# Four step tables in place of one walk: each engine's own order through the turns of an attention layer

## Chip, cores and metric

One core of one Trainium2 chip. The metric is device time in microseconds (us) of one execution of the whole program; lower is better. Measured differences under about 0.5% can't be told from none here.

## The reference, cut to what matters

Four residual layers on x of 2 x 512 x 512, each behind a layernorm: a one-head attention, a ternary feed-forward layer, a 32-head attention with 8 key/value heads, and the same feed-forward layer again. The change lies in the third.

```python
x = x + _L0_attn_a_ref(_layernorm(x), Wqkv, bqkv, Wo, bo)
x = x + _L0_ffn_ref(_layernorm(x), w_gate, w_up, w_down)
x = x + _L0_attn_b_ref(_layernorm(x), wq, wk, wv, wo)      # the layer of the change
x = x + _L0_ffn_ref(_layernorm(x), w_gate, w_up, w_down)

# _L0_attn_b_ref, for each of 2 sequences (here cut to its steps; 256-token constants follow the input)
q = rope(x @ wq.T)                     # 32 heads of 128
k = rope(x @ wk.T); v = x @ wv.T       # 8 heads, each serves 4 q heads
scores = (q @ k.T) / sqrt(128) * scale # scale: 0.5 / 1.5 / 1 by key, for query rows from 107 on
probs = softmax(scores + causal)
out = (probs @ v) @ wo.T
```

## The kernel before, in words

Everything is fp32 split in two fp32r parts: a rounded `_hi` part (ScalarE copies it) and the rest, `_lo` (VectorE or GpSimd subtracts). A product is three matmuls: `s_lo*m_hi`, `s_hi*m_lo`, `s_hi*m_hi` (lines 1066 to 1068).

The third layer is 16 **units** `u = 2g + b`: group g (one key/value head with its 4 query heads) times sequence b. A unit has four query tiles k = 0 to 3 of 128 rows and four heads h. Units run as a software pipeline: while unit u does scores, the key, value and query projections of unit u+1 and the last value products of unit u-1 are mixed in. A step is (name, d, argument), d = 1 for the next unit, -1 for the last one, 0 for this one:

- `s (k,h)`: PE multiplies q by k into bank 3 or 4 (width 128(k+1)). VectorE: for k = 0 first the row scale (L1014), then the reciprocal of the sum of the head before (`sums`, L1044), then a custom instruction that adds the causal mask, writes `prob` and reduces `nmax` (L1020). ScalarE: `normalize` of the head before (L661, waits for that reciprocal), then the exponential of this head with its sum (L708).
- `t (k,kt)`: PE transposes key tile kt of the four probabilities of tile k (L1300, needs all four normalised), ScalarE copies `pt_hi` (L717), VectorE subtracts `pt_lo` (L1028).
- `pv (k,kt)`: PE multiplies by v with `pt_hi` twice (L1074) and `pt_lo` once (L1077). With kt = k the tile is complete: ScalarE `o_hi` (L720), VectorE `o_lo` (L1032).
- `y k`: output projection, 8 matmuls with `o_hi` (L1074), 4 with `o_lo` (L1077); VectorE adds it to x (L1038).
- `kv`, `kv_out`, `kt`: key and value projection, rope and v split (L689, L970 to L975), transpose of k (L1275) and its split: ScalarE L694 and L695, VectorE L979 to L987, of which the last lets `k_done` go, for which PE's `q (2,0)` waits.
- `q (h,half)`, `q_out h`: query projection, its rope on VectorE (L996 to L998) and GpSimd (L506), then `qT_hi` on ScalarE (L699), `qT_lo` on GpSimd (L512).
- `w j`: split of weight piece j of the next group, ScalarE L551, GpSimd L442. `gu`: the same for the feed-forward layer, in the last unit. `ln`: the layernorm for the last layer, mixed into the last unit: stages a (statistics), b (centre), t (transposes, L1086), c (`xn_hi` L557, `xn_lo` L777).

The order is written by hand. `unit_order` builds one list of steps: the 16 scores, behind each the `fill` of that place, and turns and value products at fixed distances. `walk` runs that list on every engine, and each engine does its part of a step. So the four engines pass the steps in the same order; only ScalarE has two exceptions, `early=((2,2),(3,2))`, where it takes a turn ahead of the fill. Engines meet through semaphores alone, and each executes in order: what waits holds all that is behind it.

```python
for k in range(TB):
    for h in range(GH):
        order.append(("s", 0, (k, h)))
        if (k, h) in early:
            order.append(("t", *turn_at[(k, h)]))
        order += fill[(k, h)]
```

Of the kernel before, what the change touches and what calls it, by code (L numbers as in the profile page):

```python
# [54 lines left out]
def build(nc, x_in, weights, bqkv, bo, rope_q, rope_k, masks, out):  # L55
    with ExitStack() as ctx:
# [235 lines left out]
        def unit_order(b, first, last, group_first, group_last, early=()):  # L292
            fill = {
                (0, 0): [("q_out", 0, 3), ("kv", 1, 0)],
                (0, 1): [("kv", 1, 1)],
                (0, 2): [("y", -1, 2)],
                (0, 3): [("kv", 1, 2), ("kv_out", 1, 0)],
                (1, 0): [("kv", 1, 3)],
                (1, 1): [("q", 1, (0, 0))],
                (1, 2): [("q", 1, (0, 1)), ("kv_out", 1, 1)],  # L300
                (1, 3): [("y", -1, 3)],
                (2, 0): [("q", 1, (1, 0)), ("kt", 1, 0), ("q_out", 1, 0)],
                (2, 1): [("q", 1, (1, 1))],
                (2, 2): [("q", 1, (2, 0))],
                (2, 3): [("q", 1, (2, 1))],
                (3, 0): [("y", 0, 0), ("q_out", 1, 1)],
                (3, 1): [("y", 0, 1)],
                (3, 2): [("q", 1, (3, 0)), ("q_out", 1, 2)],
                (3, 3): [("q", 1, (3, 1))],
            }  # L310
            if b == 0:
                if not group_first:
                    for i, at in enumerate(((1, 3), (2, 0), (2, 1), (2, 2))):
                        fill[at].append(("w", 0, 6 + i))
                if not group_last:
                    fill[(2, 3)].append(("w", 2, 0))
                    fill[(3, 1)].append(("w", 2, 1))
            elif not group_last:
                for i in range(4):
                    fill[(0, i)].append(("w", 1, 2 + i))  # L320


            turn_at, use_at = {}, {}
            for back in (-1, 0):
                for tile in range(TB):
                    for kt in range(tile + 1):
                        at = 4 * TB * back + GH * (tile + 1) + kt + 1
                        for when, table in ((at, turn_at), (at + 1, use_at)):
                            if 0 <= when < 4 * TB:
                                table[divmod(when, GH)] = (back, (tile, kt))  # L330
            if last:

                fill[(0, 0)].append(("gu", 0, 0))
                for at, stages in (((0, 1), "a0"), ((0, 2), "a1 b0"), ((1, 0), "t0 b1 a2"),
# [4 lines left out]
                    fill[at] += [("ln", 0, (w[0], 3, int(w[1]))) for w in stages.split()]  # L339
            order = []  # L340
            for k in range(TB):
                for h in range(GH):
                    order.append(("s", 0, (k, h)))
                    if (k, h) in early:
                        order.append(("t", *turn_at[(k, h)]))
                    order += fill[(k, h)]
                    if (k, h) in use_at:
                        order.append(("pv", *use_at[(k, h)]))
                    if (k, h) in turn_at and (k, h) not in early:
                        order.append(("t", *turn_at[(k, h)]))  # L350
            keep = []
            for what, d, arg in order:
                if d == -1 and first:
                    continue
                if d == 1 and last and what != "w":
                    continue
                keep.append((what, d, arg))
            return keep
# [16 lines left out]
        def walk(eng, run, early=()):  # L375
# [56 lines left out]
        def _(pool):  # L432
# [99 lines left out]
            walk(pool, run)  # L532
# [5 lines left out]
        def _(act):  # L538
# [125 lines left out]
            def run(what, g, b, arg, flags):  # L664
# [741 lines left out]
```

## Time and profile before

| what | us |
|---|---|
| median of 3 runs | 1257.47 |
| lowest and highest | 1255.64, 1260.42 |
| span of the profiled execution | 1256.6 |
| third layer's 16 units | about 284 to 1072 |
| one group of two units, middle | 99.6 |

The page gives the span, from the first to the last instruction; the profiled execution's own time is that span and a little around it, and the span lies 0.9 below the median of the runs, inside their scatter of 4.8. PE is busy 94% of the span, and a matmul of 512 columns is shown with some 390 ns though the next one starts 227 to 230 ns after it, so a small gap between two starts shows as no idle time at all. Units are counted from 0; unit 5 (group 2, b = 1) runs from 522.98 to 573.41.

### The profile page before, as it was taken

Reading aid. Unit: us, or ns where it says so; the run is one execution under the profiler, and the core shown is the slowest. Engines: PE = TensorE matmul, PEld = TensorE weight load, DVE = VectorE, ACT = ScalarE, POOL = GpSimd, SP = SyncE. Lnnn points to the kernel's source line nnn. Section 1 sums busy time; section 2 is a strip of 40 time slices with the busy share of each in tenths; the row PEclk is TensorE's granted clock in tenths of the full one; section 3 lists DMA queues with packets and bytes.
Section 4 is the critical chain, followed back from the end, with each engine's and each line's share of the span. In section 5 each row is a group of like instructions: output and inputs, shape, how many; then the busy total and the mean of one; then the engine's idle time right before and its main releaser. Section 6 shows DMA issues by size and latency. Waiting matters only on the chain.

```text
span 1256.6 us, 19381 instructions
## 1 busy us (share of the span) xinstructions
PE 1180.7 (94%) x5976; PEld 966.8 (77%) x5976; DVE 842.6 (67%) x2055; ACT 661.9 (53%) x1490; POOL 455.1 (36%) x366
## 2 busy tenths in 40 slices
PE   5879999978999999999999999999999987999997
PEld 4658887867878878778878788788887865788886
DVE  6576665886576666676675766766757666676654
ACT  3634434235656655665755665666665665434321
POOL 5114445452333422531532532432343330144423
PEclk9989999998999999999999999999999999999999
DMA  5002212010100200200110110110110010021101
GB/s 205 9 9 76 75 58 70 23 34 1 51 1 18 59 9 8 54 22 0 50 33 0 50 33 0 42 42 0 33 50 0 18 42 1 25 64 62 58 9 59
DMA packets 24666, 45.76 MB, mean 36 GB/s; under 512 B 2864, under 2 KB 2864, under 8 KB 24624
## 3 DMA queue, kind: packets, MB, share of 16 engines
q1 hardware_dynamic: 22752, 41.43, 11.1%
q10 hardware_dynamic: 1872, 3.80, 0.8%
q8 instruction: 22, 0.36, 0.1%
q14 instruction: 20, 0.16, 0.0%
HBM read 43.12 MB, written 2.10 MB: 36 GB/s over the span
## 4 chain that ended last, share of the span: by engine, by line
PE 64%; DVE 18%; ACT 8%; issue 7%; POOL 2%; DMA 1%; ACTq 0%; DVEq 0%; POOLq 0%
PE bank L1066 13%; PE bank L1068 13%; PE bank L1067 13%; PE bank L1074 10%; PE bank L1077 6%; PE bank L1300 4%; DVE pt_lo L1028 2%; ACT prob L708 2%; DVE rq_sin L997 2%; DVE rq_sin L998 1%; PE bank L1215 1%; PE bank L1213 1%; DVE prob L1020 1%; DVE rq_cos L996 1%; POOL f_val L461 1%
## 5 line engine op out<-in xcount | busy, mean ns | idle before, releaser
L661 ACT ACTIVATE prob<-prob,rec 128x128 f32<-128x128 f32 (+3 forms) x256 | 144.1, 563 | 260.6 <-DVE rec L1044 258.9
L506 POOL TENSOR_TENSOR rq_cos<-rq_cos,rq_sin 128x512 f32<-128x512 f32 x64 | 84.0, 1313 | 297.4 <-DVE rq_sin L998 297.4
L1028 DVE TENSOR_TENSOR pt_lo<-bank,pt_hi 128x512 fp32r<-128x512 f32 x160 | 110.3, 689 | 112.6 <-ACT pt_hi L717 111.5
L461 POOL TENSOR_TENSOR f_val<-f_val,f_sgn 128x512 f32<-128x512 f32 x60 | 83.0, 1384 | 182.1 <-DVE f_val L884 182.1
L1066 PE MATMUL bank<-xn_hi,wgu_lo 128*128 128x512 f32 x352 | 142.0, 403 | 3.0 <-DVE xn_lo L777 2.9
L708 ACT ACTIVATE prob<-prob,nmax 128x128 f32<-128x128 f32 (+3 forms) x256 | 141.1, 551 | 2.9 <-DVE nmax L1020 2.9
L1067 PE MATMUL bank<-xn_lo,wgu_hi 128*128 128x512 f32 x352 | 141.3, 401 | 0.0
L1068 PE MATMUL bank<-xn_hi,wgu_hi 128*128 128x512 f32 x352 | 141.1, 401 | 0.0
L512 POOL TENSOR_TENSOR qT_lo<-rq_cos,qT_hi 128x512 fp32r<-128x512 f32 x60 | 77.5, 1291 | 141.5 <-ACT qT_hi L699 141.5
L717 ACT ACTIVATE pt_hi<-bank 128x512 fp32r<-128x512 f32 x160 | 94.1, 588 | 41.3 <-PE bank L1300 40.6
L1066 PE MATMUL bank<-xn_hi,wq_lo 128*128 128x512 f32 x256 | 102.5, 401 | 6.8 <-DVE k_lo L987 4.9
L1020 DVE CUSTOM_DVE_ANT_0 prob<-bank,tab_m 128x256 f32<-128x256 f32 (+2 forms) x192 | 103.5, 539 | 0.0
L1074 PE MATMUL bank<-wo_lo,o_hi 128*128 128x512 f32 x256 | 100.7, 393 | 2.2 <-ACT o_hi L720 1.4
L1068 PE MATMUL bank<-xn_hi,wq_hi 128*128 128x512 f32 x256 | 101.4, 396 | 0.0
L1067 PE MATMUL bank<-xn_lo,wq_hi 128*128 128x512 f32 x256 | 101.4, 396 | 0.0
L1066 PE MATMUL bank<-k_hi,qT_lo 128*128 128x256 f32 (+2 forms) x256 | 97.4, 380 | 3.6 <-DVE nmax L1020 3.6
L1074 PE MATMUL bank<-wo_hi,o_hi 128*128 128x512 f32 x256 | 100.0, 391 | 0.0
L1300 PE MATMUL bank<-ident,prob 128*128 128x128 f32 x640 | 95.9, 272 | 0.6 <-ACT prob L661 0.6
L1300 PEld LDWEIGHTS bank<-ident,prob 128*128 128x128 f32 x640 | 79.0, 140 | 17.6 <-ACT prob L661 1.1
L619 ACT ACTIVATE f_abs<-f_z 128x512 f32<-128x512 f32 x44 | 27.8, 632 | 110.8 <-DVE f_z L910 110.8
L1068 PE MATMUL bank<-k_hi,qT_hi 128*128 128x256 f32 (+2 forms) x256 | 83.0, 324 | 0.0
L1067 PE MATMUL bank<-k_lo,qT_hi 128*128 128x256 f32 (+2 forms) x256 | 82.9, 324 | 0.0
(149 smaller groups left out, 3002.7 us busy)
## 6 DMA issues: line engine op xcount, KB each, us to landing
raw<-weights SPq DMA_DIRECT2D x150, 256.0 KB, 2.6
x<-x ACTq DMA_DIRECT2D x8, 256.0 KB, 6.8
out<-x SPq DMA_DIRECT2D x8, 256.0 KB, 2.0
tab_q<-rope_q ACTq DMA_DIRECT2D x1, 512.0 KB, 7.7
tab_k<-rope_k ACTq DMA_DIRECT2D x1, 512.0 KB, 8.5
tab_m<-masks ACTq DMA_DIRECT2D x1, 384.0 KB, 9.0
a_bo<-bo ACTq DMA_DIRECT2D x1, 256.0 KB, 6.9
a_bias<-bqkv ACTq DMA_DIRECT2D x1, 1.5 KB, 6.6
```

The source lines that it names most:

```text
L461: pool.tensor_tensor(f_val[:, slot, :], f_val[:, slot, :], f_sgn[:, slot, :], ALU.mult)\
L506: pool.tensor_tensor(rq_cos[:, h % 2, :], rq_cos[:, h % 2, :], rq_sin[:, h % 2, :], ALU.add).then_inc(q_sum, 1)
L661: act.activation(prob[k % 2][:, h, 0:w], prob[k % 2][:, h, 0:w], ACT.Copy, scale=rec[:, k, h:h + 1]).then_inc(norm_done, 1)
L708: act.activation(prob[k % 2][:, h, 0:w], prob[k % 2][:, h, 0:w], ACT.Exp, bias=nmax[:, k, h:h + 1], scale=-1.0, accum_out=esum[:, k, h:h + ...
L717: act.activation(pt_hi[:, par, :], bank[5 + par][:], ACT.Copy).then_inc(pth_done, 1)
L1020: dve.tensor_tensor_reduce(p_out, src, causal[:, 512 - w:512], -SCALE, -LOWEST, ALU.add, ALU.min, nmax[:, k, h:h + 1]).then_inc(min_done, 1)
L1028: dve.tensor_tensor(pt_lo[:, par, :], bank[5 + par][:], pt_hi[:, par, :].bitcast(F32), ALU.subtract).then_inc(ptl_done, 1)
L1066: pe.matmul(out_ap, s_lo, m_hi, start=start and i == 0, stop=False)
L1067: pe.matmul(out_ap, s_hi, m_lo, start=False, stop=False)
L1068: r = pe.matmul(out_ap, s_hi, m_hi, start=False, stop=stop and i == n - 1)
L1074: pe.matmul(out_ap, a, b, start=start and i == 0, stop=False)
L1300: r = pe.transpose(bank[5 + par][:, P * h:P * h + P], prob[k % 2][:, h, P * kt:P * kt + P], ident[:])
```

## The change

`unit_order` no longer builds the order; it only filters a table that it is handed. There are four tables, `PE_UNIT`, `POOL_UNIT`, `ACT_UNIT` and `DVE_UNIT`, each a full list of the steps that its engine has in a unit, and `walk` takes the engine's table. Two parts of `s` become steps of their own: `norm (k,h)` on ScalarE (the normalisation of the head before) and `scale (0,h)` on VectorE (the row scale), and the tables place them freely. No instruction is added or removed; the data, buffers, semaphores and counts stay. For PE and GpSimd the table spells out the order they had. `FIRST_UNIT` and `LAST_TURN` stay as they are.

```diff
-        def unit_order(b, first, last, group_first, group_last, early=()):
-            fill = {
-                (0, 0): [("q_out", 0, 3), ("kv", 1, 0)],
...
+        def unit_order(table, b, first, last, group_first, group_last):
+            order = []
+            for what, d, arg in table:
+                if (d == -1 or (what, arg) == ("norm", (0, 0))) and first:
+                    continue
...
+        ACT_UNIT = [
+            ("w", 1, 2), ("gu", 0, 0), ("q_out", 0, 3), ("norm", 0, (0, 0)), ("s", 0, (0, 0)),
+            ("pv", -1, (2, 2)), ("w", 1, 3), ("s", 0, (0, 1)), ("t", -1, (3, 0)), ("w", 1, 4),
...
+        DVE_UNIT = [
+            ("scale", 0, (0, 0)), ("s", 0, (0, 0)), ("ln", 0, ("a", 3, 0)), ("scale", 0, (0, 1)),
+            ("q_out", 0, 3), ("s", 0, (0, 1)), ("scale", 0, (0, 2)), ("pv", -1, (2, 2)), ("t", -1, (3, 0)),
...
-            walk(pool, run)
+            walk(pool, run, POOL_UNIT)
...
+                elif what == "norm":
+                    k, h = arg
+                    normalize(16 * u + GH * k + h - 1, k if h else (k - 1) % TB, (h - 1) % GH)
                 elif what == "s":
                     k, h = arg
                     c = 16 * u + GH * k + h
-                    if not (flags[0] and k == 0 and h == 0):
-                        normalize(c - 1, k if h else (k - 1) % TB, (h - 1) % GH)
...
-            walk(act, run, early=((2, 2), (3, 2)))
+            walk(act, run, ACT_UNIT)
...
+                elif what == "scale":
+                    h = arg[1]
+                    dve.wait_ge(s_done, 16 * u + h + 1)
+                    dve.tensor_tensor(prob[0][:, h, 0:P], bank[3 + h % 2][:, 0:P], rowscale, ALU.mult)\
+                       .then_inc(s_scaled, 1)
...
-            walk(dve, run)
+            walk(dve, run, DVE_UNIT)
...
-            walk(pe, run)
+            walk(pe, run, PE_UNIT)
```

Three places of the new order. Lines are 6 to 11 higher in the changed kernel (normalise L661 is L667, exponential L708 is L715, `pt_hi` L717 is L724, `qT_hi` L699 is L705, weight split L551 is L557, k copies L694 and L695 are L700 and L701). REGISTER_ALU and ISA rows only prepare a wait.

ScalarE, a middle unit with b = 1, heads (0,1) and (0,2), before:

```order
L661 ACTIVATE prob_107<-prob_107,rec 128x128
L707 REGISTER_ALU
L708 ACTIVATE prob_107,esum<-prob_107,nmax 128x128
L52 REGISTER_ALU
L551 ACTIVATE wq_hi<-raw 128x512
L716 REGISTER_ALU
L717 ACTIVATE pt_hi<-bank 128x512
```

and in the changed kernel:

```order
L52 REGISTER_ALU
L557 ACTIVATE wq_hi<-raw 128x512
L714 REGISTER_ALU
L715 ACTIVATE prob_107,esum<-prob_107,nmax 128x128
L723 REGISTER_ALU
L724 ACTIVATE pt_hi<-bank 128x512
L52 REGISTER_ALU
L557 ACTIVATE wq_hi<-raw 128x512
L723 REGISTER_ALU
L724 ACTIVATE pt_hi<-bank 128x512
L667 ACTIVATE prob_107<-prob_107,rec 128x128
```

Before, the turn `t (3,0)` (`pt_hi`) stands behind normalise (0,1), the exponential and a weight split. Now it and the next turn stand ahead of normalise (0,1), and one weight split comes between them.

ScalarE, the same unit, third score tile (`prob_107` holds tiles 0 and 2, `prob_114` tiles 1 and 3), before:

```order
L661 ACTIVATE prob_114<-prob_114,rec 128x256
L707 REGISTER_ALU
L708 ACTIVATE prob_107,esum<-prob_107,nmax 128x384
L693 REGISTER_ALU
L694 ACTIVATE k_hi<-bank 128x128
L695 ACTIVATE k_hi<-bank 128x384
L698 ISA
L699 ACTIVATE qT_hi<-rq_cos 128x512
L661 ACTIVATE prob_107<-prob_107,rec 128x384
```

and in the changed kernel:

```order
L699 REGISTER_ALU
L700 ACTIVATE k_hi<-bank 128x128
L701 ACTIVATE k_hi<-bank 128x384
L714 REGISTER_ALU
L715 ACTIVATE prob_107,esum<-prob_107,nmax 128x384
L704 ISA
L705 ACTIVATE qT_hi<-rq_cos 128x512
L667 ACTIVATE prob_114<-prob_114,rec 128x256
L723 REGISTER_ALU
L724 ACTIVATE pt_hi<-bank 128x512
```

The two k copies moved ahead of exponential (2,0); the normalisation of head (1,3) (L667 on `prob_114`), which the turn `t (1,0)` on PE needs, moved behind that exponential and behind `qT_hi`. `pt_hi` of that turn moved ahead of exponential (2,1).

VectorE, the same unit, from the query rope `q (2,1)` on, before (L996 to L998 rope, L1032 `o_lo`, L1044 and L1020 the score step (3,0)), and then in the changed kernel (L1055 and L1031 the score step, L1003 to L1005 rope, L1043 `o_lo`):

```order
L996 TENSOR_TENSOR rq_cos<-bank,tab_q 128x512
L997 TENSOR_TENSOR rq_sin<-bank,tab_q 64x512
L998 TENSOR_TENSOR rq_sin<-bank,tab_q 64x512
L1032 TENSOR_TENSOR o_lo<-bank,o_hi 128x512
L1044 RECIPROCAL rec<-esum 128x1
L1020 ISA prob_114,nmax<-bank,tab_m 128x512
L1020 ISA nmax 128x1
```

```order
L1055 RECIPROCAL rec<-esum 128x1
L1031 ISA prob_114,nmax<-bank,tab_m 128x512
L1031 ISA nmax 128x1
L1003 TENSOR_TENSOR rq_cos<-bank,tab_q 128x512
L1004 TENSOR_TENSOR rq_sin<-bank,tab_q 64x512
L1005 TENSOR_TENSOR rq_sin<-bank,tab_q 64x512
L1043 TENSOR_TENSOR o_lo<-bank,o_hi 128x512
```

The score step (3,0) moved ahead of the rope and of `o_lo` of tile 1, for which the last four matmuls of `y 1` wait.

## Rows read from the trace of the kernel before

**Rows 1.** Page, section 1: busy us (share of the span) x instructions
```profile
PE 1180.7 (94%) x5976; PEld 966.8 (77%) x5976; DVE 842.6 (67%) x2055; ACT 661.9 (53%) x1490; POOL 455.1 (36%) x366
```

**Rows 2.** Waits of PE, 400 to 1000 us: total us, times, longest
```profile
PE bank L1077 <- DVE pt_lo L1028: 5.7, 12, 0.7
PE bank L1074 <- ACT pt_hi L717: 5.4, 12, 0.6
PE bank L1066 <- DVE k_lo L987: 3.6, 12, 0.3
```

**Rows 3.** Timeline, unit 5, first score tile: start, duration, engine, [idle before]
```profile
529.03 0.74 DVE L1020 CUSTOM_DVE_ANT_0 prob<-prob,tab_m 128x128 f32<-128x128 f32 x1
...
530.00 1.07 PE L1077 MATMUL bank<-wo_hi,o_lo 128*128 128x512 f32 x4
...
530.74 0.57 ACT L717 ACTIVATE pt_hi<-bank 128x512 fp32r<-128x512 f32 x1
...
531.37 0.50 PE L1074 MATMUL bank<-pt_hi,v_lo 128*128 128x512 f32 x1 [0.29 <-ACT pt_hi L717]
...
532.35 0.27 DVE L1020 CUSTOM_DVE_ANT_0 prob<-prob,tab_m 128x128 f32<-128x128 f32 x1
...
532.43 0.60 PE L1300 MATMUL bank<-ident,prob 128*128 128x128 f32 x4
...
537.62 0.41 PE L1074 MATMUL bank<-pt_hi,v_lo 128*128 128x512 f32 x1
...
538.64 0.60 PE L1300 MATMUL bank<-ident,prob 128*128 128x128 f32 x4
```

**Rows 4.** Timeline, unit 5, third score tile
```profile
549.44 0.60 PE L1275 MATMUL bank<-ident,xn_tmp 128*128 128x128 f32 x4
...
549.78 0.62 ACT L708 ACTIVATE prob<-prob,nmax 128x384 f32<-128x384 f32 x1
...
550.40 0.26 ACT L694 ACTIVATE k_hi<-bank 128x128 fp32r<-128x128 f32 x1
...
551.07 0.29 DVE L979 TENSOR_TENSOR k_tmp<-bank,tab_m 128x128 f32<-128x128 f32 x1 [1.32 <-ACT k_hi L695]
...
551.79 0.60 PE L1300 MATMUL bank<-ident,prob 128*128 128x128 f32 x4
...
553.20 0.47 PE L1066 MATMUL bank<-xn_hi,wq_lo 128*128 128x512 f32 x1 [0.29 <-DVE k_lo L987]
...
555.63 0.69 DVE L1028 TENSOR_TENSOR pt_lo<-bank,pt_hi 128x512 fp32r<-128x512 f32 x1
...
556.38 0.50 PE L1077 MATMUL bank<-pt_lo,v_hi 128*128 128x512 f32 x1 [0.73 <-DVE pt_lo L1028]
```

**Rows 5.** Timeline, unit 5, second value product and output projection
```profile
561.42 0.69 DVE L1032 TENSOR_TENSOR o_lo<-bank,o_hi 128x512 fp32r<-128x512 f32 x1
...
565.68 1.07 PE L1077 MATMUL bank<-wo_hi,o_lo 128*128 128x512 f32 x4
```

**Rows 6.** Waits of PE in the last unit, 1021 to 1072 us
```profile
PE bank L1074 <- ACT pt_hi L717: 4.4, 6, 2.0
...
PE bank L1077 <- DVE pt_lo L1028: 2.3, 4, 0.8
...
PE bank L1086 <- DVE xn_lo L777: 2.1, 2, 1.1
```

**Rows 7.** Timeline, last unit, two of its matmuls
```profile
1026.88 0.50 PE L1074 MATMUL bank<-wo_lo,o_hi 128*128 128x512 f32 x1 [1.40 <-ACT o_hi L720]
...
1050.90 0.50 PE L1074 MATMUL bank<-pt_hi,v_lo 128*128 128x512 f32 x1 [1.99 <-ACT pt_hi L717]
```

**Rows 8.** Timeline, unit 0, its first exponential
```profile
279.36 1.28 ACT L708 ACT_TABLE_LOAD   x1
...
281.77 0.40 ACT L708 ACTIVATE prob<-prob,nmax 128x128 f32<-128x128 f32 x1 [1.12 <-DVE nmax L1020]
...
284.25 0.55 PE L1066 MATMUL bank<-k_hi,qT_lo 128*128 128x256 f32 x1 [1.78 <-DVE nmax L1020]
```

More of the change, by code:

```diff
@@ L286, in _ @@
             sp.wait_ge(stored, 16 * NT)
-        def unit_order(b, first, last, group_first, group_last, early=()):
-            fill = {
-                (0, 0): [("q_out", 0, 3), ("kv", 1, 0)],
[L295 to L334, printed above, removed]
[4 rows of a table removed]
-                    fill[at] += [("ln", 0, (w[0], 3, int(w[1]))) for w in stages.split()]
-            order = []
[L341 to L353, printed above, removed]
-                    continue
-                if d == 1 and last and what != "w":
-                    continue
-                keep.append((what, d, arg))
-            return keep
@@ new lines, in unit_order @@
+        def unit_order(table, b, first, last, group_first, group_last):
+            order = []
+            for what, d, arg in table:
+                if (d == -1 or (what, arg) == ("norm", (0, 0))) and first:
+                    continue
+                if what == "w":
+                    wanted = b == 1 and not group_last if 2 <= arg < 6 else \
+                        b == 0 and not (group_first if arg >= 6 else group_last)
+                    if not wanted:
+                        continue
+                elif what in ("ln", "gu") and not last or d == 1 and last:
+                    continue
+                order.append((what, d, arg))
+            return order
@@ new lines, in build @@
+        PE_UNIT = [
[12 rows of a table added]
+        ]
+        POOL_UNIT = [
[5 rows of a table added]
+        ]
+        ACT_UNIT = [
+            ("w", 1, 2), ("gu", 0, 0), ("q_out", 0, 3), ("norm", 0, (0, 0)), ("s", 0, (0, 0)),
+            ("pv", -1, (2, 2)), ("w", 1, 3), ("s", 0, (0, 1)), ("t", -1, (3, 0)), ("w", 1, 4),
+            ("t", -1, (3, 1)), ("norm", 0, (0, 1)), ("kv_out", 1, 0), ("norm", 0, (0, 2)), ("s", 0, (0, 2)),
[8 rows of a table added]
+            ("norm", 0, (3, 0)), ("s", 0, (3, 1)), ("norm", 0, (3, 1)), ("t", 0, (2, 0)), ("norm", 0, (3, 2)),
+            ("t", 0, (2, 1)), ("s", 0, (3, 2)), ("w", 2, 1), ("norm", 0, (3, 3)), ("q_out", 1, 2),
+            ("t", 0, (2, 2)), ("s", 0, (3, 3)),
+        ]
@@ L361, in build @@
+        DVE_UNIT = [
[14 rows of a table added]
+        ]
         FIRST_UNIT = [("kv", 0, 0), ("kv", 0, 1), ("ln", 0, ("tail", 2, 5)), ("kv", 0, 2), ("kv", 0, 3),
@@ L373, in build, with walk @@
                      ("ln", 0, ("c", 3, 6))]
-        def walk(eng, run, early=()):
+        def walk(eng, run, table):
             for what, _, arg in FIRST_UNIT:
@@ L385, in group @@
                     first, last = group_first and b == 0, group_last and b == 1
-                    for what, d, arg in unit_order(b, first, last, group_first, group_last, early):
+                    for what, d, arg in unit_order(table, b, first, last, group_first, group_last):
                         if what == "w":
@@ L1009, in run @@
                     p_out = prob[k % 2][:, h, 0:w]
-                    dve.wait_ge(s_done, c + 1)
-                    src = bank[3 + h % 2][:, 0:w]
                     if k == 0:
-                        dve.tensor_tensor(p_out, src, rowscale, ALU.mult).then_inc(s_scaled, 1)
                         dve.wait_ge(s_scaled, GH * u + h + 1)
                         src = p_out
+                    else:
+                        dve.wait_ge(s_done, c + 1)
+                        src = bank[3 + h % 2][:, 0:w]
                     if not (flags[0] and k == 0 and h == 0):
```

41 rows, old and new, of tables (ACT_UNIT, DVE_UNIT, PE_UNIT, POOL_UNIT) are left out of this document.

## Prediction

> **What bounds the kernel now.** First the page: PE is busy 94% of the span, VectorE 67%, ScalarE 53% [rows 1]. PE is the bound, and the change touches no instruction of it, so all that can be won or lost is time in which PE stands. The changed orders are ScalarE's and VectorE's; that these engines wait less is worth nothing by itself. Second, the waits of PE in the middle of the layer: three kinds, each 12 times in six groups, so once in every unit on average [rows 2]: for `pt_lo`, for `pt_hi`, for the last piece of k. They sum to 14.7 us in 600, 2.45 a group. The listed idle time is less than what is lost, since a matmul is shown longer than its pitch, so I go third to the timeline and compare starts. Four matmuls of 512 columns take 1.07 [rows 3]: three pitches and one matmul of 0.39, a pitch of 0.23.
>
> Unit 5 (b = 1), first score tile: the four matmuls of `y 2` start at 530.00, so the value product could start at 530.92 and the next turn, three matmuls later, at 531.61. They start at 531.37 and 532.43 [rows 3]: 0.82 lost. PE waited for `pt_hi`, whose copy starts only at 530.74 [rows 3], behind a normalisation and a weight split. One value product later a start at 537.62 is followed by the turn at 538.64 [rows 3], 1.02 where 0.69 would do: 0.33. A unit with b = 0 has no weight splits there and shows neither. Third score tile, in both units: PE's query projection waits until 553.20 for k, and the value product's last matmul until 556.38 for `pt_lo` [rows 4]. The last unit, which has no projections to fill PE, waits 4.4, 2.3 and 2.1 for `pt_hi`, `pt_lo` and `xn_lo` [rows 6], and 1.40 for `o_hi` [rows 7].
>
> **The change, part by part.** I pass each engine's new list with the durations that the trace shows, taking at each step the later of "engine free" and "input there".
>
> *PE and GpSimd* keep their order, and so do the weight loads: 0.
>
> *First tile, b = 1.* ScalarE now takes turn (3,0) ahead of normalise (0,1), with one weight split fewer in front. That normalisation waited for a reciprocal that VectorE does after the exponential; it is needed only by a turn of the next tile. By starts: `qT_hi` 525.6 (GpSimd's sum ends there), normalise 526.1, exponential 526.8, `o_hi` 527.1, split 527.6, exponential 528.2, copy 528.6 instead of 530.74 [rows 3]. PE's product at 530.92 finds it, and VectorE has the rest at 529.9. The second loss goes too, since `pt_lo` there waited behind `kv_out`, whose ScalarE part is now early. 0.82 + 0.33 = 1.15 a unit, seven units: **-8.1**. Bounds: 0 (another input late in its place) and -8.1.
>
> *Third tile, both units.* The k transposes are done on PE at 549.44 + 0.60 = 550.04, but the copy starts at 550.40 behind exponential (2,0) [rows 4]. Now it goes first: 0.33 earlier, and VectorE's k block at 550.74 for 551.07 [rows 4]. Behind that block VectorE has a score step and a rope before `pt_lo` at 555.63 [rows 4], all in unchanged order and back to back, so `pt_lo` comes 0.33 earlier and PE's last wait ends 0.33 earlier. Against that: ScalarE stands idle for the k transposes, then does the exponential (0.7), `qT_hi` (0.5) and only then normalisation (1,3), which ends about 2.5 after the transposes, 552.5. PE's turn started at 551.79 [rows 4]. It will wait some 0.6. This new wait costs nothing as long as it is shorter than the waits behind it in the same stretch, which it is: PE then finds k there, and still arrives before `pt_lo`. So a wait changes its name and 0.33 remains, 14 units: **-4.6**. Bounds: -4.6 and, if the turn wait were to stay on top, +0.6 a unit less 0.33, +3.8.
>
> *Fourth tile.* VectorE takes score (3,0) before the rope and `o_lo` of tile 1. `o_lo` ran at 561.42, its matmuls at 565.68 [rows 5], a reserve of 3.6. The score step itself takes 0.8, and it first waits for its scores and for exponential (2,3), which itself stands later on ScalarE: `o_lo` comes 2.2 later in b = 1 and 2.7 later in b = 0. Reserve left 1.4 and 0.9: 0. In b = 0 `o_hi` comes just when `y 1` begins, reserve about 0, so between 0 and 0.3 a unit lost there; I take 0.
>
> *Unit 0.* The first exponential is preceded by a table load, 1.28, done at 280.64 while ScalarE had to wait for `nmax` until 281.77 [rows 8]. Now `q_out 3` stands ahead of it, which waits for GpSimd until 281.6. Load 282.2 to 283.5, exponential then; PE's score step at 284.25 [rows 8] waits 0.35 more. Then the k block gives 0.8 here, as PE waited longest for it in this unit: **-0.4**. By the Trainium skill (ScalarE: Activation LUTs, What ACT_TABLE_LOAD costs) a switch takes a drain beside the load, 2.66 us in all; by an estimate from that figure this term would be +1.0 and the total 1.4 higher. The row shows the load alone, and the idle time behind it would hide a drain.
>
> *Last unit.* Same pass, with the layernorm steps. `o_hi` for `y 2` stood behind two feed-forward weight splits [rows 7]; these go first, and although the first normalisation is then 0.65 later, PE gains 0.8. Turn (3,1) on VectorE is freed of a residual add: 1.7 gained by then. Stage c of the layernorm stands before `o_hi`, so both waits for `xn_lo` [rows 6] go: 4.1. The swapped normalisation (1,3) gives 1.0 back at turn (1,0). The wait of 1.99 at 1050.90 [rows 7], where `pt_hi` stood behind a normalisation that waited for VectorE, an exponential and a layernorm copy, goes: 5.4. One more wait for the layernorm before `y 1` goes: 6.5, and the turns of the last tile give 1.4 more: **-7.9** at the start of the last turns, whose order is unchanged. Bounds: 0 and -15.7, which is every start gap of that unit.
>
> Sum: -8.1 - 4.6 - 0.4 - 7.9 = -21.0. The profiled execution has 1256.6 and what lies around its span; its span lies 0.9 below the median 1257.47, so I lay the sum on the median: **1236.5**.
>
> **Rivals.**
> *A port between VectorE and GpSimd.* A mask-and-minimum step of 128 columns took 0.74 at 529.03 [rows 3] while GpSimd split a weight, against 0.27 for its neighbours. The new VectorE list puts three such steps and scales ahead of `o_lo` (2,2), and in b = 1 GpSimd has two operations in a row there. Held for two of them (1.3 each), `o_lo` would be 1.1 late, and the later turn about as much at times: 8 to 11 of the gain gone, 1246. Against: one hold of 0.5 is all that the row shows, and the reserve is 0.9. The Trainium skill (SBUF — State Buffer, on the shared port pair) has the later of two such instructions block fully until the first is over, which is this rival's worst case. Chance 0.10.
>
> *Only the last unit gains.* In the middle groups a new wait eats what the old one cost: the turn (1,0) wait of 0.6, `o_hi` at `y 1`. For: reserves there are near 0. Against: the VectorE row that sets the end moves earlier. 1257.5 - 7.9 = 1249.6. Chance 0.11.
>
> *ScalarE turns the bound, worst in b = 0 (slower).* There it has five weight splits of 0.5 in tiles 3 and 4, and exponential (2,2) now stands behind turn (1,1), a normalisation and a split. VectorE's reciprocals wait for each exponential before the next score's mask step: (2,3), (3,0), then the rope and `o_lo`. If this loop of the two engines runs x later than I pass it, PE loses x in every unit at `y 1`, beyond the reserves of 0 to 1.4. It decides the sign when 21 + 6.3 us are lost, about 2 us in each of 14 units; at 2.2 a unit the time is 1267. For: every exponential and reciprocal is in that loop. Against: VectorE and ScalarE are at two thirds and less [rows 1]. Chance 0.08.
>
> *It does nothing.* Waits swap names everywhere, within 0.5%: 1256. Chance 0.08.
>
> **How the numbers follow.** Forecast 0.63, with its own range 1231 to 1243 (the last unit's term is a pass over some 70 steps, good to 4; the middle terms to 3). Range: from 1231 up to the case of the last unit alone, 1250; left out are slower, no change and a gain beyond all I pass, under 0.2 together. Faster by over 0.5% (6.3 us, about what can be told from nothing here): 0.63 + 0.10 + 0.11 = 0.84. Within 0.5%: 0.08. Slower: 0.08.
>
> **What the changed profile should show.** In b = 1 the start gap of 0.82 at the value product after `y 2` gone. ScalarE's k copy right at the end of its transposes, with idle time before it. A new wait of PE for normalised probabilities at turn (1,0), 0.5 to 0.6 in every unit, and no more wait for k. The wait for `pt_lo` still there, ended 0.33 earlier. Group period 97.8 for 99.6. The last unit shorter by 6 to 9. I am wrong if PE waits for `o_lo` or `o_hi` at `y 1`, or if the turn wait adds to the others.

## The result, and the profile after

The changed kernel takes 1229.85 us (median of 4 runs, 1228.55 to 1231.4), the kernel before beside it 1257.37. The ratio is 0.9774, 95% interval 0.9752 to 0.9795: faster by 2.1 to 2.5%. The forecast was 1236.5 with 1231 to 1250: the direction was right, the gain was larger than forecast and the time lies 1.15 below the range.

The profiled execution took 1229.36, its span 1227.6. Its page, section 1 (busy time, share, instructions), then a line of section 4 (the chain that ended last, by engine) and one of section 5 (ScalarE's normalisation):

```profile
PE 1174.3 (96%) x5976; PEld 966.9 (79%) x5976; DVE 833.5 (68%) x2055; ACT 652.2 (53%) x1490; POOL 453.6 (37%) x366
...
PE 85%; DVE 6%; ACT 5%; POOL 2%; issue 2%; DMA 1%; POOLq 0%; ACTq 0%; DVEq 0%
...
L667 ACT ACTIVATE prob<-prob,rec 128x128 f32<-128x128 f32 (+3 forms) x256 | 142.2, 556 | 41.5 <-DVE rec L1055 39.7
```

The instruction counts are those of [rows 1]. The chain now runs over PE for 85%. The same line of the page of before:

```profile
PE 64%; DVE 18%; ACT 8%; issue 7%; POOL 2%; DMA 1%; ACTq 0%; DVEq 0%; POOLq 0%
```

PE's waits from 400 to 1000 us, where [rows 2] had three kinds that summed to 14.7, are one kind in the changed kernel:

```profile
PE bank L1311 <- ACT prob L667: 4.0, 12, 0.3
```

That is the new wait at turn (1,0) which the prediction named. The third score tile of unit 5, changed kernel, timeline (start, duration, engine, [idle before]):

```profile
539.78 0.60 PE L1286 MATMUL bank<-ident,xn_tmp 128*128 128x128 f32 x4
...
540.41 0.28 ACT L700 ACTIVATE k_hi<-bank 128x128 fp32r<-128x128 f32 x1 [0.88 <-PE bank L1286]
...
540.96 0.62 ACT L715 ACTIVATE prob<-prob,nmax 128x384 f32<-128x384 f32 x1
...
541.56 0.63 ACT L705 ACTIVATE qT_hi<-rq_cos 128x512 fp32r<-128x512 f32 x1
...
542.12 0.28 DVE L994 TENSOR_TENSOR k_lo<-k_tmp,k_hi 128x128 fp32r<-128x128 f32 x1
542.26 1.28 POOL L518 TENSOR_TENSOR qT_lo<-rq_cos,qT_hi 128x512 fp32r<-128x512 f32 x1 [2.98 <-ACT qT_hi L705]
...
542.64 0.66 PE L1311 MATMUL bank<-ident,prob 128*128 128x128 f32 x4 [0.34 <-ACT prob L667]
...
543.66 0.39 PE L1077 MATMUL bank<-xn_hi,wq_lo 128*128 128x512 f32 x1
...
545.72 0.50 PE L1088 MATMUL bank<-pt_lo,v_hi 128*128 128x512 f32 x1
```

ScalarE idles for the k transposes and copies k at once; the turn waits; the projection at 543.66 waits for nothing. From the transposes to the matmul with `pt_lo` it is 545.72 - 539.78 = 5.94, before 556.38 - 549.44 = 6.94 [rows 4]: 1.0 less where the prediction had 0.33. The row that explains it is the last piece of k, at 542.12 with 0.28. The same piece in unit 5 of the kernel before, which the prediction does not use:

```profile
551.63 1.28 POOL L512 TENSOR_TENSOR qT_lo<-rq_cos,qT_hi 128x512 fp32r<-128x512 f32 x1 [2.88 <-ACT qT_hi L699]
552.07 0.98 DVE L987 TENSOR_TENSOR k_lo<-k_tmp,k_hi 128x128 fp32r<-128x128 f32 x1
552.98 0.15 DVE L1044 RECIPROCAL rec<-esum 128x1 f32<-128x1 f32 x1
```

GpSimd's `qT_lo` starts 0.44 ahead of VectorE's piece and ends at 552.91; VectorE's piece takes 0.98 instead of 0.28 and ends 0.14 behind it. In the changed kernel the exponential stands between the k copies and `qT_hi` on ScalarE, GpSimd starts 0.14 after VectorE's piece, and the piece is short. The view by tile (instructions, then min/median/max ns, first and last start) says that this holds in nearly every unit; before:

```profile
L987 DVE TENSOR_TENSOR k_lo<-k_tmp,k_hi x16: 275/994/1000, 271.6 to 999.9; 128x128 fp32r<-128x128 f32 x16
```

First score tile of unit 5, changed kernel, PE:

```profile
521.32 1.07 PE L1088 MATMUL bank<-wo_hi,o_lo 128*128 128x512 f32 x4
522.23 0.39 PE L1085 MATMUL bank<-pt_hi,v_lo 128*128 128x512 f32 x1
...
522.91 0.60 PE L1311 MATMUL bank<-ident,prob 128*128 128x128 f32 x4
...
528.05 0.39 PE L1085 MATMUL bank<-pt_hi,v_lo 128*128 128x512 f32 x1
...
528.86 0.60 PE L1311 MATMUL bank<-ident,prob 128*128 128x128 f32 x4
```

The first gap is gone: 0.91 after four matmuls, then 0.68. Of the second, 0.12 is left: the turn starts 0.81 behind its value product, before 1.02 where 0.69 would do [rows 3]. From the first row to the last it is 7.54, before 538.64 - 530.00 = 8.64 [rows 3], 1.10 less.

Unit 0, changed kernel (the table load, the exponential behind it, PE's score step):

```profile
278.83 1.28 ACT L715 ACT_TABLE_LOAD   x1
...
280.12 0.40 ACT L715 ACTIVATE prob<-prob,nmax 128x128 f32<-128x128 f32 x1
...
281.24 0.55 PE L1077 MATMUL bank<-k_hi,qT_lo 128*128 128x256 f32 x1 [2.20 <-DVE nmax L1031]
```

PE waits 2.20 for 1.78 [rows 8], 0.42 more, where 0.35 was forecast. The load ends at 280.11 and the exponential starts at 280.12: nothing stands between them. The Trainium skill (ScalarE: Activation LUTs, What ACT_TABLE_LOAD costs) has a drain beside the load, 2.66 in all; the load's own 1.28 agrees with this row, and a drain is not seen behind it here.

The last unit, changed kernel, PE's waits from 997 to 1043 us:

```profile
PE bank L1311 <- ACT prob L667: 2.4, 3, 1.1
PE bank L1085 <- ACT pt_hi L724: 1.9, 5, 0.7
PE bank L1088 <- DVE pt_lo L1039: 0.3, 1, 0.3
PE bank L1085 <- DVE o_lo L1043: 0.3, 1, 0.3
```

No wait for `xn_lo` is left, and `pt_hi` and `pt_lo` fell from 4.4 and 2.3 [rows 6] to 1.9 and 0.3. The wait for normalised probabilities (`prob`) rose to 2.4, from 0.6 in the same view of before.

**What is compared below.** "Layer" is the time from the first row scale of unit 0 to PE's last turn in one profiled execution (797.87 before, 772.21 after, 25.66 less), "group" the mean distance of VectorE's last k piece from one pair of units to the next (99.65 and 97.21). Behind the last turn every profile has 178.4. Ahead of the layer nothing was changed, yet the first row scale lies between 276.7 and 281.3 from one profile to the next (280.4 before, 276.9 after); so the layer is a sharper measure of an order than the whole time, and it is read beside the ratio. Of the 3.4 between these two, 1.1 is there by 79 us, and most of the rest comes with the granted clock of TensorE, here before and then changed (window, its length, busy times of PE, PEld, DVE, ACT, POOL with instructions, granted clock, DMA share, GB/s):

```profile
80.00:90.00 10.00, 7.38 (x34) 5.54 (x33) 4.09 (x8) 4.60 (x7) 0.00 (x0) 0.84 0.00 0
90.00:100.00 10.00, 10.00 (x41) 8.07 (x40) 8.16 (x11) 4.89 (x10) 4.80 (x4) 0.93 0.22 79
```

```profile
80.00:90.00 10.00, 7.38 (x39) 5.62 (x38) 5.90 (x9) 6.66 (x11) 1.79 (x2) 1.00 0.00 0
90.00:100.00 10.00, 10.00 (x45) 8.03 (x44) 7.86 (x12) 4.10 (x8) 5.25 (x5) 1.00 0.22 80
```

The clock reaches into the layer too, in its first and its last unit, by up to 2.7 in a profile; where it does, it is said below. The sharpest measure is therefore the **stretch**: from the start of PE's k transposes in a unit to its first matmul with `pt_lo` after them, 6.94 and 5.94 in unit 5 above. The table has its mean over units with b = 0 and with b = 1, unit 0 left out; among these units of one profile it varies by 0.08 at most. Each ratio is to runs of the kernel before taken beside that kernel, whose median lay between 1257.4 and 1259.8, so it is not the quotient of the two medians of this table.

| kernel | median | ratio, 95% | layer | group | stretch, b = 0 and 1 |
|---|---|---|---|---|---|
| before | 1257.37 | 1 | 797.87 | 99.65 | 6.97, 6.93 |
| changed | 1229.85 | 0.9774 (0.9752 to 0.9795) | 772.21 | 97.21 | 5.94, 5.94 |
| e1_hold_back | 1241.15 | 0.9851 (0.9829 to 0.9873) | 782.27 | 98.53 | 6.64, 6.64 |
| e2_third_tile | 1243.03 | 0.9874 (0.9852 to 0.9896) | 784.98 | 97.62 | 5.94, 5.94 |
| e3_norm_first | 1232.02 | 0.9787 (0.9765 to 0.9808) | 772.27 | 97.06 | 5.94, 5.94 |
| e4_first_tile | 1257.35 | 0.9977 (0.9963 to 0.9992) | 796.63 | 99.12 | 6.97, 7.25 |
| e5_last_unit | 1249.3 | 0.9936 (0.9912 to 0.9959) | 789.99 | 99.63 | 6.97, 6.93 |
| e6_fourth_tile_back | 1228.39 | 0.9774 (0.9753 to 0.9796) | 769.76 | 96.92 | 5.94, 5.93 |
| e7_turn_before_rope | 1228.7 | 0.9778 (0.9756 to 0.9799) | 768.72 | 96.64 | 5.17, 5.18 |
| e8_both | 1226.95 | 0.9751 (0.9731 to 0.9770) | 769.08 | 96.54 | 5.19, 5.19 |
| e9_both_wo | 1218.01 | 0.9677 (0.9657 to 0.9698) | 760.03 | 95.57 | 5.19, 5.19 |
| e10_short_op | 1245.18 | 0.9894 (0.9874 to 0.9913) | 787.37 | 98.20 | 6.25, 6.22 |
| e11_hold_back_short | 1231.85 | 0.9779 (0.9760 to 0.9798) | 772.69 | 97.11 | 5.94, 5.94 |

### The profile page after: what moved, and what is told of

The parts are those of the page before. It is cut to its first block, busy times and chain, and to the rows that moved or that the text cites. A ratio compares the mean times of both kernels' runs of the same rounds, so it can differ in the third digit from the quotient of the medians.

```text
span 1227.6 us, 19381 instructions
## 1 busy us (share of the span) xinstructions
PE 1174.3 (96%) x5976; PEld 966.9 (79%) x5976; DVE 833.5 (68%) x2055; ACT 652.2 (53%) x1490; POOL 453.6 (37%) x366
## 4 chain that ended last, share of the span: by engine, by line
PE 85%; DVE 6%; ACT 5%; POOL 2%; issue 2%; DMA 1%; POOLq 0%; ACTq 0%; DVEq 0%
PE bank L1077 17%; PE bank L1078 17%; PE bank L1079 17%; PE bank L1085 16%; PE bank L1088 9%; PE bank L1311 6%; PE bank L1226 1%; PE bank L1224 1%; ACT prob L715 1%; POOL f_val L467 1%; PE bank L1097 1%; DVE xn_tmp L778 1%; ACT qT_hi L705 1%; DVE f_off L886 1%; PE bank L1286 1%
## 5 line engine op out<-in xcount | busy, mean ns | idle before, releaser
L667 ACT ACTIVATE prob<-prob,rec 128x128 f32<-128x128 f32 (+3 forms) x256 | 142.2, 556 | 41.5 <-DVE rec L1055 39.7
L715 ACT ACTIVATE prob<-prob,nmax 128x128 f32<-128x128 f32 (+3 forms) x256 | 142.4, 556 | 39.3 <-DVE nmax L1031 38.7
L724 ACT ACTIVATE pt_hi<-bank 128x512 fp32r<-128x512 f32 x160 | 95.0, 594 | 113.9 <-PE bank L1311 113.8
L1031 DVE CUSTOM_DVE_ANT_0 prob<-bank,tab_m 128x256 f32<-128x256 f32 (+2 forms) x192 | 104.1, 542 | 0.0
```

Of the source, the lines that this page charges most:

```text
L667: act.activation(prob[k % 2][:, h, 0:w], prob[k % 2][:, h, 0:w], ACT.Copy, scale=rec[:, k, h:h + 1]).then_inc(norm_done, 1)
L715: act.activation(prob[k % 2][:, h, 0:w], prob[k % 2][:, h, 0:w], ACT.Exp, bias=nmax[:, k, h:h + 1], scale=-1.0, accum_out=esum[:, k, h:h + ...
L724: act.activation(pt_hi[:, par, :], bank[5 + par][:], ACT.Copy).then_inc(pth_done, 1)
L1031: dve.tensor_tensor_reduce(p_out, src, causal[:, 512 - w:512], -SCALE, -LOWEST, ALU.add, ALU.min, nmax[:, k, h:h + 1]).then_inc(min_done, 1)
```

## The experiments

The theory after the result: the third tile's surplus is the hold of VectorE's last k piece by GpSimd, which the new order lifts, since the exponential now comes between the k copies and `q_out (1,0)`. The rival: ScalarE's k copy and exponentials alone, in their new places, are worth more than was passed.

### e1_hold_back: `qT_hi` right behind the k copies again

```diff
  ACT_UNIT
-            ("kt", 1, 0), ("s", 0, (2, 0)), ("q_out", 1, 0), ("norm", 0, (2, 0)),
+            ("kt", 1, 0), ("q_out", 1, 0), ("s", 0, (2, 0)), ("norm", 0, (2, 0)),
```

> The changed kernel with one ScalarE step put elsewhere: qT_hi of head 0 (q_out 1,0) directly behind the two k copies, ahead of exponential (2,0). GpSimd's subtraction that waits for it then runs 0.5 to 0.6 us earlier, across VectorE's last k piece (k_tmp minus k_hi, two SBUF inputs). Theory of the hold (most of the surplus gain in the third tile came because this VectorE instruction, 0.99 us before and 0.28 in the changed kernel, no longer meets a GpSimd instruction): it takes 0.98 again, pt_lo comes about 0.7 later, PE loses 0.5 to 0.7 in each of 15 units: 8 to 10 us, 1238 to 1240. Theory of the early copy (the gain comes because ScalarE copies k right after its transposes): that stays, so 1230, within 1 us.

Measured: the layer is 10.06 longer than in the changed kernel, the stretch 0.70 longer in every unit from unit 1 on, ratio 0.9851. Timeline, unit 5:

```profile
549.00 1.28 POOL L518 TENSOR_TENSOR qT_lo<-rq_cos,qT_hi 128x512 fp32r<-128x512 f32 x1 [2.41 <-ACT qT_hi L705]
...
549.44 0.99 DVE L994 TENSOR_TENSOR k_lo<-k_tmp,k_hi 128x128 fp32r<-128x128 f32 x1
```

GpSimd again starts 0.44 ahead and the piece takes 0.99. But this edit also puts a copy of 0.6 ahead of the exponential on ScalarE, so alone it does not part the two theories; e11 does.

### e10_short_op and e11_hold_back_short: the hold lifted without moving a step

GpSimd's subtraction for head 0 of the query works on 16 columns; the other columns of that low part are left out. e10 does this in the order of before, e11 in that of e1.

```diff
-                    pool.tensor_tensor(qT_lo[:, b, h, :], rq_cos[:, h % 2, :],
-                                       qT_hi[:, b, h, :].bitcast(F32), ALU.subtract).then_inc(q_lo, 1)
+                    cols = slice(0, SEQ if h else 16)
+                    pool.tensor_tensor(qT_lo[:, b, h, cols], rq_cos[:, h % 2, cols],
+                                       qT_hi[:, b, h, cols].bitcast(F32), ALU.subtract).then_inc(q_lo, 1)
...
+            dve.memset(qT_lo[:, 1, 0, :].bitcast(F32), 0.0)
```

> The order of before in every engine; only GpSimd's subtraction for qT_lo of head 0 works on 16 columns instead of 512 (the low part of the other columns is left out, so the output is less exact), and one memset stands ahead of the layer. Nothing is moved. Theory (the hold of VectorE's last k piece by this GpSimd operation is on the path): the piece takes 0.28 for 1.0 and VectorE's reciprocal, score step and pt_lo behind it come 0.7 earlier, PE's wait for k goes: 0.4 to 0.7 less in 15 units, layer 6 to 10 us shorter, 1248 to 1252. Rival (the piece is long for another reason, or the 0.7 is covered): it stays 1.0 or the layer is shorter by under 2, 1256 to 1258.

> e1_hold_back (the changed kernel with q_out (1,0) back ahead of exponential (2,0)) with the short GpSimd subtraction of e10. Theory (e1 lost its 10 us of the layer by the hold): nearly all comes back, layer 772 to 775 for 782.3, about 1231 to 1234. Rival (e1 lost them because ScalarE's copy of 0.5 delays the exponential and normalisation (1,3) behind it): the layer stays 779 to 783, 1238 to 1241.

Measured: e10's layer is 10.50 shorter than before, its time 1245.18, ratio 0.9894; e11's is 9.58 shorter than e1's, within 0.5 of the changed kernel's. (In e11's profile the granted clock fell to 0.50 in the last unit, which costs it 1.4; in the changed kernel's it fell in unit 0, which costs that one 1.1.) The last k piece by tile in e10:

```profile
L996 DVE TENSOR_TENSOR k_lo<-k_tmp,k_hi x16: 274/280/282, 268.8 to 986.7; 128x128 fp32r<-128x128 f32 x16
```

This settles it: with no step moved at all, a shorter GpSimd operation shortens a VectorE instruction in 15 units from 0.99 to 0.28, and the layer by 0.70 in each. e1's loss was the hold too, and not ScalarE's copy. The stretch shows the two causes apart, and that they add:

| stretch, b = 0 and 1 | GpSimd's operation across the piece | not across it |
|---|---|---|
| k copies behind the exponential | 6.97, 6.93 (before) | 6.25, 6.22 (e10) |
| k copies at once | 6.64, 6.64 (e1) | 5.94, 5.94 (changed, e2, e11) |

The hold is worth 0.70 to 0.72 in either row, the earlier copy 0.28 to 0.33 in either column. That the exponential stands behind `qT_hi` in e1 and e11 and ahead of it in the changed kernel makes no difference (e11 and changed). e10's time came out below the 1248 of its own expectation, and its layer just above its 6 to 10: nothing covers the 0.7. Nor does anything else of the shorter operation show: outside the stretch e10's units are as long as before within 0.02. The Trainium skill (SBUF — State Buffer, SBUF: two separate sides) says that VectorE with two SBUF inputs and GpSimd share a port pair under an exclusive lock, and that the one that starts second blocks until the first is done; the rows agree, since the piece of before ends just behind the GpSimd operation and not by its own length. The subtraction just ahead of it, 384 columns with one input from a bank, overlaps the same GpSimd operation before and keeps its length: median 0.552 by tile before, 0.550 in e10.

### e2_third_tile: the third tile's new ScalarE order alone

The order of before on every engine, the last unit included; only ScalarE's steps from `norm (2,0)` to `s (2,1)` are placed as in the change.

```diff
  ACT_UNIT
-            ("norm", 0, (2, 0)), ("s", 0, (2, 0)), ("kt", 1, 0), ("q_out", 1, 0), ("w", 0, 7),
-            ("norm", 0, (2, 1)), ("s", 0, (2, 1)), ("w", 0, 8), ("ln", 0, ("c", 3, 2)), ("t", 0, (1, 0)),
+            ("kt", 1, 0), ("s", 0, (2, 0)), ("q_out", 1, 0), ("norm", 0, (2, 0)), ("w", 0, 7),
+            ("w", 0, 8), ("ln", 0, ("c", 3, 2)), ("t", 0, (1, 0)), ("norm", 0, (2, 1)), ("s", 0, (2, 1)),
```

> The order of before with only ScalarE's third tile changed, in all units but the last: k copies first, then exponential (2,0), qT_hi, normalisation (1,3), weight splits, turn (1,0). By the traces this part is worth 0.87 in each of 15 units: 1257.4 - 13 = 1244. By my blind figure of 0.33: 1252.5. If the two parts of the change need each other, less than 6 gained.

Measured: layer 12.89 shorter, though its profile has a fall of the clock in the last unit that costs 2.7 (see e4); group 2.03 shorter, 1.01 a unit; the piece at 0.28. Of this 0.72 a unit is the hold (e10: 1.45 a group), and 0.29 is left for the k copy's earlier place, the forecast's 0.33. The stretch, 5.94, is that of the changed kernel: this new order of ScalarE alone gives the whole gain of the third tile.

### e3_norm_first: the new turn wait taken away

```diff
  ACT_UNIT
-            ("kt", 1, 0), ("s", 0, (2, 0)), ("q_out", 1, 0), ("norm", 0, (2, 0)),
+            ("norm", 0, (2, 0)), ("kt", 1, 0), ("s", 0, (2, 0)), ("q_out", 1, 0),
```

> The changed kernel with the normalisation of head (1,3) (norm 2,0) put ahead of the k copies, into ScalarE's idle time there. PE's new wait for normalised probabilities at turn (1,0), a start gap of 0.51 in every unit, goes. Theory of the covered wait: the wait for pt_lo behind it is set by VectorE's chain k, score, rope, which does not move, so that gap grows by as much; time as the changed kernel, 1230 within 2. Rival, that the turn wait is paid in full: 15 times 0.5, 1222.

Measured: the stretch, which holds both the turn and the value product, is 5.94 as in the changed kernel; layer 772.27 for 772.21, ratio 0.9787 with an interval that overlaps the changed kernel's. The wait of 0.34 at the turn is covered by what stands behind it (the value product's wait for `pt_lo`), as the prediction had it.

### e4_first_tile: the first tile alone

The change's two tables up to the value product `pv (-1; 3,3)`, the order of before from there on and in the last unit.

```diff
  ACT_UNIT, first tile
-            ("norm", 0, (0, 1)), ("s", 0, (0, 1)), ("w", 1, 3), ("t", -1, (3, 0)),
-            ("norm", 0, (0, 2)), ("s", 0, (0, 2)), ("w", 1, 4), ("t", -1, (3, 1)),
+            ("w", 1, 3), ("s", 0, (0, 1)), ("t", -1, (3, 0)), ("w", 1, 4),
+            ("t", -1, (3, 1)), ("norm", 0, (0, 1)), ("kv_out", 1, 0), ("norm", 0, (0, 2)), ("s", 0, (0, 2)),
```

> The order of before with only the first tile's order of ScalarE and VectorE changed, in all units but the last. The traces give 0.83 in each of the 7 units with b = 1, my blind figure was 1.15: 1257.4 - 5.8 = 1251.6 against 1249.3. In units with b = 0 nothing. Rival, that the layer is paced by the third tile and swallows it: 1257.

Measured: layer only 1.24 shorter, ratio 0.9977: the expectation missed. Two causes, both in rows. PE in unit 3, third tile, of before and then of e4:

```profile
453.00 0.34 PE L1068 MATMUL bank<-k_hi,qT_hi 128*128 128x384 f32 x1
453.57 0.47 PE L1066 MATMUL bank<-xn_hi,wq_lo 128*128 128x512 f32 x1 [0.24 <-DVE k_lo L987]
```

```profile
451.67 0.33 PE L1116 MATMUL bank<-k_hi,qT_hi 128*128 128x384 f32 x1
452.59 0.47 PE L1114 MATMUL bank<-xn_hi,wq_lo 128*128 128x512 f32 x1 [0.59 <-DVE k_lo L1031]
```

Of the 1.1 won in the first tile, 0.35 is given back in the same unit at the wait for k (0.57 and 0.92 between the starts; the stretch is 7.25 for 6.93), which the held k piece still sets in e4. The group is 0.53 shorter. From the end of one stretch to the k transposes of the next unit, e4 is 0.98 shorter where that leads into a unit with b = 1, and 0.14 longer where it leads into one with b = 0 (42.38 for 42.24): the new first tile loses a little in the units without weight splits, which neither the prediction nor the expectation had. The other part is the clock: from the last pair's k piece to the last turn, where the last unit's order is that of before, e4 takes 81.05 and before 78.31, 2.7 longer. Its windows there (length, busy times of PE, PEld, DVE, ACT, POOL, granted clock, DMA):

```profile
1046.00:1047.00 1.00, 0.00 (x0) 0.00 (x0) 0.19 (x1) 1.00 (x4) 0.00 (x0) 1.00 0.00 0
...
1050.00:1051.00 1.00, 1.00 (x6) 0.91 (x5) 0.61 (x2) 0.36 (x1) 0.00 (x0) 0.50 0.00 0
1051.00:1052.00 1.00, 1.00 (x5) 0.90 (x4) 0.61 (x4) 0.81 (x2) 0.00 (x0) 0.50 0.00 0
```

The granted clock is 0.50, the 1.2 GHz level, after PE stood still for 1.99 (the first row lies in that stop). The kernel before has the same stop [rows 7] and a granted clock of 1.00 behind it. So a fall of the clock after such a stop comes in one execution and not in another, and it is left out of the account of the order: with it out, e4 is worth 0.53 x 7 = 3.7. e2 has the same order in its last unit, the same stop of 1.99 and the same fall, and is 2.7 longer there too:

```profile
1036.00:1037.00 1.00, 1.00 (x5) 0.95 (x4) 0.94 (x4) 0.49 (x1) 0.00 (x0) 0.50 0.00 0
```

### e5_last_unit: the last unit alone

The order of before, and the change's tables for the last unit only.

```diff
-                    for what, d, arg in unit_order(table, b, first, last, group_first, group_last):
+                    for what, d, arg in unit_order(last_table if last else table, b, first, last,
+                                                   group_first, group_last):
```

> The order of before in units 0 to 14, the new tables of ScalarE and VectorE in the last unit alone. My blind figure is 7.9 us, the trace of the changed kernel shows 7.7: 1249.6. If the last unit gains only because the units before hand over earlier: 1255 to 1257.

Measured: layer 7.88 shorter, ratio 0.9936, group 99.63: the term of 7.9 stands.

### e6_fourth_tile_back: the fourth tile as before

```diff
  ACT_UNIT
-            ("s", 0, (3, 0)), ("w", 2, 0), ("pv", 0, (1, 1)),
+            ("w", 2, 0), ("pv", 0, (1, 1)), ("s", 0, (3, 0)),
  DVE_UNIT
-            ("s", 0, (3, 0)), ("q", 1, (2, 1)), ("pv", 0, (1, 1)),
+            ("q", 1, (2, 1)), ("pv", 0, (1, 1)), ("s", 0, (3, 0)),
```

> The changed kernel with the score step (3,0) back behind the rope and o_lo of tile 1 on VectorE, and its exponential behind o_hi on ScalarE. I costed this part of the change at nothing, by reserves of 0.9 and 1.4 us before the output projection: 1230 within 2. Rival, that score (3,0) ahead of the rope is what keeps the loop of exponential and reciprocal short: 3 us or more slower, 1233 or above. Rival, that o_hi at its limit costs 0.3 in each b = 0 unit: 1228.

Measured: layer 2.45 shorter than in the changed kernel; the ratio, 0.9774, is the same, so in the whole time this does not stand out. Of the 2.45, 1.1 is no part of the order: in the changed kernel's profile the clock fell in unit 0 behind a stop of PE of 1.88, in e6's profile it did not behind a stop of 1.89, and unit 0's stretch is 7.01 and 5.94. The changed kernel:

```profile
297.00:298.00 1.00, 1.00 (x4) 1.00 (x4) 0.33 (x2) 1.00 (x3) 0.00 (x0) 0.50 0.00 0
```

What is left lies between the stretch of a unit with b = 0 and the next k transposes, 42.87 in the changed kernel and 42.65 in e6: 0.2 in each of six units with b = 0, 1.3 in all. The fourth tile is a small loss of the change.

### e7, e8, e9: can it be better?

e7 takes both small waits of the third tile away: `norm (2,0)` as in e3, and on VectorE the turn ahead of the rope.

```diff
  DVE_UNIT
-            ("q", 1, (1, 1)), ("t", 0, (1, 0)),
+            ("t", 0, (1, 0)), ("q", 1, (1, 1)),
```

> The changed kernel with two moves: the normalisation of head (1,3) ahead of the k copies on ScalarE, and pt_lo of turn (1,0) ahead of the rope of head 1 on VectorE. If VectorE's chain k, score, rope, pt_lo sets the end of the third tile's wait, as the theory of the covered wait says, both waits go, about 0.9 in each of 15 units: 1230 - 13 = 1217. If something else ends the wait there, or the rope, now 0.7 later, is waited for by someone, no more than 4 us are gained: 1226 or above.

Measured: layer 3.5 shorter than the changed kernel's, not 13. The stretch is 0.76 shorter from unit 1 on, not far from the 0.9 hoped for, but between that of a unit with b = 0 and the next k transposes it is 1.16 longer. PE's waits in e7 from 400 to 1000 us, and its timeline in unit 4:

```profile
PE bank L1085 <- POOL wo_lo L448: 8.0, 6, 1.3
```

```profile
497.52 2.52 POOL L448 TENSOR_TENSOR wo_lo<-raw,wo_hi 128x512 fp32r<-128x512 f32 x2
...
500.18 0.49 PE L1085 MATMUL bank<-wo_lo,o_hi 128*128 128x512 f32 x1 [1.31 <-POOL wo_lo L448]
```

In the changed kernel that wait is not there. GpSimd does two splits of 1.3 in a row and ends at 500.04; PE comes earlier now and meets it. The first of them had its input since 493 but stands in GpSimd's list behind the rope sum of `q (1,1)`, which waits for VectorE. e8 joins e6 and e7; e9 moves that split ahead of the sum:

```diff
  POOL_UNIT
-            ("q", 1, (1, 1)), ("w", 0, 8),
+            ("w", 0, 8), ("q", 1, (1, 1)),
```

> The changed kernel with the edits of e6 (fourth tile's score step back) and e7 (normalisation (2,0) ahead of the k copy, VectorE's turn (1,0) ahead of the rope) together. If they add: layer 772.2 - 2.4 - 3.5 = 766.3, time 1225 to 1228. If PE then waits longer for wo_lo, as it does in e7 (1.3 in every unit with b = 0): no more than e7, 768 to 769.

> e8_both, and in GpSimd's table the weight split w 8 ahead of the rope sum of q (1,1) instead of behind it. Theory (e7's gain was eaten by PE's wait of 1.3 for GpSimd's last wo_lo, since the split is done but the queue is late by one operation of 1.25): that wait goes, 1.2 less in 6 groups, 7 less than e8, layer 758 to 760, time 1217 to 1220. Rival (the rope sum is then late by as much and PE waits for qT of head 1 instead): no difference to e8.

Measured: e8 769.08, no more than e7, so PE's wait for GpSimd takes whatever is won ahead of it. e9 760.03 and 1218.01 us, 9.05 less layer than e8, ratio 0.9677 to before: faster than both kernels, 1% below the changed one (the intervals lie apart). From the second pair of units on, a pair is 1.24 shorter in e9 (96.79 and 95.55), about the wait of 1.3; in the rest of the 9.05 the clock has a part, since it fell in e8's last unit (1.3) and in e9's unit 0 (1.0). Its profile has no wait of PE for `wo_lo` and a group of 95.57.

## Why the prediction was off, by its own steps

The layer, 797.87 before and 772.21 in the changed kernel, cut into the parts that the forecast speaks of ("between" is the time from the end of one stretch to the k transposes of the next unit):

| part | forecast | before | changed | measured |
|---|---|---|---|---|
| unit 0: up to its stretch, and its stretch | -0.4 | 26.34 | 26.00 | -0.3 |
| stretch of the third tile, 14 units | -4.6 | 97.34 | 83.15 | -14.2 |
| between, from b = 0 into b = 1, 7 times | -8.1 | 304.50 | 299.75 | -4.8 |
| between, from b = 1 into b = 0, 7 times | 0 | 295.70 | 296.88 | +1.2 |
| rest of unit 14, and the last unit | -7.9 | 73.99 | 66.43 | -7.6 |
| sum | -21.0 | 797.87 | 772.21 | -25.7 |

**The step that failed** is the third tile's "VectorE ... all in unchanged order and back to back, so `pt_lo` comes 0.33 earlier". The term was -4.6 and measures -14.2: 1.0 a unit. VectorE's order was unchanged there; its durations were not. One row, the last k piece, was 0.98 long for a reason outside VectorE's list, and `q_out (1,0)` on ScalarE sets when GpSimd starts: it keeps its place in the list, but the exponential that stood ahead of the k copies now stands between them and it. The pass took the trace's durations as given where a hold was in them. The 0.33 itself was right: the k copy's earlier place gives 0.28 to 0.33, with the hold (before and e1) and without it (e10 and e11). Alone the two are worth 1.01 a unit (e2), and in the change as much.

**What hid half of it.** The surplus of the third tile is 9.6, yet the layer is only 4.7 shorter than forecast. The two "between" rows were forecast at -8.1 together, with the fourth tile in them at 0, and measure -3.6: 4.5 less. So the forecast sum lies nearer to the measured one than its terms do, and that is luck: two errors of opposite sign.

**The port rival** had the mechanism and looked in one direction only: it asked which new pair of operations could be held, and not which old pair would be let go. The loss that it named did not appear in PE's waits.

**The first tile** was right in its mechanism and too large in its term. In unit 5 the first gap went and 0.2 of the second, 1.10 for 1.15 by starts. Over the whole way between two stretches it is 0.98 in each of seven units (e4), 6.9 for 8.1, and the units with b = 0 lose 0.14 each, 1.0 in all, which were taken as 0. The third of it that e4 gives back at the k wait is not lost in the changed kernel, where the piece of k is short.

**The fourth tile** was taken as 0 with up to 0.3 a unit in b = 0 as its bound; the loss, 0.2 in each of six units with b = 0, 1.3 in all (e6), is inside that bound. With e4's 5.9 gained and this 1.3 lost, the two rows between the stretches should measure -4.6; they measure -3.6, and where the other 1.0 goes was not followed. **The last unit** came as forecast (e5: 7.9 in the layer). **Unit 0** came out at -0.3 for -0.4, but with a fall of the clock in it that costs 1.1. **The turn wait** came as named, at 0.34 idle or 0.51 by starts where 0.5 to 0.6 was said, and e3 shows it covered. The wait for `pt_lo` did not stay: that line is gone from PE's waits, since with the hold lifted only 0.2 by starts is left. The group period came to 97.21 for the forecast 97.8.

**ScalarE as the bound, no change, and only the last unit** are all out: ScalarE is at 53%, and the middle groups won 2.44 each.

The layer's 25.7 lies just below what the interval of the ratio spans, 25.8 to 31.2 us, and 1.8 below the 27.5 between the medians. Ahead of the layer the two profiles differ by 3.4 more, in code that is the same.

## What to carry to other kernels

When a step is moved, ask for each instruction beside it whether its duration in the trace is its own: compare it with the same shape elsewhere. A piece of 128 columns that takes 0.98 where its neighbour takes 0.28 is a wait that the listed waits of VectorE do not show, and the fix may be on a third engine (here a ScalarE copy that starts GpSimd). After each wait taken away, look for the queue that PE meets next: the fastest order here (e9) needed a change on GpSimd, whose order the change had left as it was.

## What the runs showed of the hardware that was not expected

VectorE's subtraction with two inputs in SBUF took 0.98 to 1.0 us instead of 0.28 whenever a GpSimd subtraction of 512 columns had started 0.44 earlier, and 0.28 when GpSimd started 0.14 later; shortening the GpSimd operation to 16 columns was enough to end it. And after one and the same stop of PE of 1.99 us, the granted clock fell to 0.50 for some us in two executions (e4, e2; 2.7 us longer each) and stayed at 1.00 in another (before); after a stop of 1.88 to 1.89 it fell in the changed kernel's and stayed in e6's.
